# Preactivated dynamic convolution: the first image in another order, and four halves stored by groups

### Which function is being tuned?

```python
def _L0_conv_ref(x, w1, b1, wk, bk, b_adap, w_fuse, b_fuse):
    N, C, H, W = x.shape
    Cm = w1.shape[0]
    f = jax.nn.relu(_conv1x1(x, w1, b1))
    pooled = x.reshape(N, C, K, H // K, K, W // K).max(axis=(3, 5))
    g = jax.nn.relu(_conv1x1(pooled, w1, b1))
    W_dyn = wk[None, None, :, None, None] * g[:, :, None, :, :] + bk[None, None, :, None, None]
    y = lax.conv_general_dilated(f.reshape(1, N * Cm, H, W), W_dyn.reshape(N * Cm, Cm, K, K),
            window_strides=(1, 1), padding=((PAD, PAD), (PAD, PAD)),
            dimension_numbers=('NCHW', 'OIHW', 'NCHW'),
            feature_group_count=N).reshape(N, Cm, H, W) + b_adap[None, :, None, None]
    return _conv1x1(y, w_fuse, b_fuse)
def _gn(v, G=32, eps=1e-5):
    g = v.reshape(B_, G, C_ // G, H_, W_)
    m = jnp.mean(g, axis=(2, 3, 4), keepdims=True)
    s = jnp.var(g, axis=(2, 3, 4), keepdims=True)
    return ((g - m) / jnp.sqrt(s + eps)).reshape(v.shape)
# K = 3, PAD = 1
x = x + _L0_conv_ref(_gn(x), L0_conv_w1, L0_conv_b1, L0_conv_wk, L0_conv_bk, L0_conv_b_adap,
                     L0_conv_w_fuse, L0_conv_b_fuse)
```

### What does the change do?

- `rouse` takes a count and makes two units of four products for each; it is called once before TensorE's wait for `zbias` and once where it stood, and only the second call is followed by a wait, for both.
- In step 0 VectorE takes all three maxima of half 3 first, then the reference and the taps, then the totals of halves 2 and 3, and the pooled maxima; before, a part of the maxima stood behind the taps.
- In step 1 the statistics of image 1 stand behind the first group's product on TensorE and behind the second wait for a product on VectorE; before, ahead of the first.
- ScalarE's total for an even step stands behind `take_st` instead of ahead of `take_f`.
- SyncE issues loads 8 and 9 right behind stores 0 and 1; before, one store later each. No load stands behind store 2.
- The last four halves are stored by groups of a third, instead of the last two.

```diff
@@ -36,6 +36,7 @@
 
 
 GROUPS = 3
+GROUPED = 4
 GPIX = CPIX // GROUPS
 
 
@@ -197,7 +198,7 @@
 
 
         def stored(h):
-            return 16 * (h // SLOTS + (GROUPS if h >= STEPS - HALVES else 1))
+            return 16 * (h // SLOTS + (GROUPS if h >= STEPS - GROUPED else 1))
 
         block = ctx.enter_context(nc.Block())
 
@@ -230,11 +231,15 @@
                 load(h)
             with nc.allow_non_contiguous_dma(reason="the first pixel of each image"):
                 sp.dma_start(pixels[:], x_d.rearrange("n p w -> p n w")[:, :, 0]).then_inc(pixels_loaded, 16)
-            for h in range(STEPS - HALVES):
+
+
+            for h in range(STEPS - GROUPED):
                 store(h)
-                if 1 <= h and h - 1 + SLOTS < STEPS:
+                if h < HALVES:
+                    load(h + SLOTS)
+                elif HALVES < h and h - 1 + SLOTS < STEPS:
                     load(h - 1 + SLOTS)
-            for h in range(STEPS - HALVES, STEPS):
+            for h in range(STEPS - GROUPED, STEPS):
                 for g in range(GROUPS):
                     store_group(h, g)
             for h in range(STEPS - SLOTS, STEPS):
@@ -379,12 +384,15 @@
             square(2, 1)
             act.wait_ge(f_zeroed, 1)
             for t in range(STEPS):
-                if HALVES <= t and t + AHEAD - 1 < STEPS:
+                ahead = HALVES <= t and t + AHEAD - 1 < STEPS
+                if ahead and t % HALVES == 1:
                     total(t + AHEAD - 1)
                 take_f(t)
                 if t + AHEAD < STEPS:
                     square(t + AHEAD, 0)
                 take_st(t)
+                if ahead and t % HALVES == 0:
+                    total(t + AHEAD - 1)
                 if t + AHEAD < STEPS:
                     square(t + AHEAD, 1)
                 take_fields(t)
@@ -451,7 +459,7 @@
                 nc.vector.tensor_copy(tapw[:], tapw_ps).then_inc(tapw_ready, 1)
 
             def product(h, g):
-                wait(dve, c_summed, GROUPS * h + g + 1)
+                dve.wait_ge(c_summed, GROUPS * h + g + 1)
 
             def add(h, g):
                 part = group(h, g)
@@ -474,17 +482,26 @@
             strip_maximum(2, 2)
             for t in range(STEPS + 1):
                 n, k = t // HALVES, t % HALVES
-                ahead, c = t + AHEAD < STEPS, t >= 1
+                ahead = t + AHEAD < STEPS
+                if t == 0:
+                    for j in range(3):
+                        strip_maximum(3, j)
+                    take_ref(2)
+                    take_tapw(0)
+                    second_total(0)
+                    second_total(1)
+                    pool_maxima(1)
+                    continue
                 product(t - 1, 0)
-                if k == 1 and n + 1 < N:
+                if k == 1 and 1 < n + 1 < N:
                     take_stats(n + 1)
-                if c:
-                    add(t - 1, 0)
+                add(t - 1, 0)
                 if ahead:
                     strip_maximum(t + AHEAD, 0)
                 product(t - 1, 1)
-                if c:
-                    add(t - 1, 1)
+                if t == 1:
+                    take_stats(1)
+                add(t - 1, 1)
                 if ahead:
                     strip_maximum(t + AHEAD, 1)
                 product(t - 1, 2)
@@ -494,13 +511,9 @@
                     take_ref(n + 2)
                 if k == 0 and n < N:
                     take_tapw(n)
-                if c:
-                    add(t - 1, 2)
+                add(t - 1, 2)
                 if ahead:
                     strip_maximum(t + AHEAD, 2)
-                if t == 0:
-                    second_total(0)
-                    second_total(1)
                 if ahead and (t + AHEAD) % HALVES == 1:
                     pool_maxima((t + AHEAD) // HALVES)
 
@@ -526,13 +539,12 @@
                 last.then_inc(a_summed, 1)
 
 
-            def rouse():
-                for u in range(1):
+            def rouse(times):
+                for u in [0, 1] * times:
                     for q in range(CHUNKS):
                         last = nc.tensor.matmul(ab_ps[q * CM:(q + 1) * CM, u, 0:5 * WID], w1_sb[:, 0:CM],
                                                 x_sb[:, 0, 0:5 * WID], start=True, stop=True)
                 last.then_inc(roused, 1)
-                pe.wait_ge(roused, 1)
 
             def project(t):
                 pe.wait_ge(f_ready, NA * (t + 1))
@@ -602,11 +614,13 @@
             pe.wait_ge(ref_ready, 1)
             nc.tensor.matmul(zb_ps, wf_sb[:], vec_sb[0:CM, 3:4], start=True, stop=True
                              ).then_inc(zb_summed, 1)
+            rouse(1)
             pe.wait_ge(zb_ready, 1)
             sum_stats(0)
             pe.wait_ge(mean_ready, 1)
             sum_ref(1)
-            rouse()
+            rouse(1)
+            pe.wait_ge(roused, 2)
             pe.wait_ge(ref_ready, 2)
             sum_gates(0)
             pe.wait_ge(stw_ready, 1)
@@ -631,14 +645,18 @@
                     project(t)
 
                 wait(pe, c_added, GROUPS * (t - 1) + (1 if ab else 0))
-                if k == 1 and n + 1 < N:
+                if k == 1 and 1 < n + 1 < N:
                     pe.wait_ge(mean_ready, n + 2)
+                if t == 1:
+                    sum_stats(1)
                 if c:
                     conv_c(t - 1, 1)
                 if ab:
                     spread(t)
 
                 wait(pe, c_added, GROUPS * (t - 1) + (2 if ab else 1))
+                if t == 1:
+                    pe.wait_ge(mean_ready, 2)
                 if k == 1 and n + 1 < N:
                     sum_gates(n + 1)
                 if k == 0 and n + 2 <= REFS:
```

### What does the profiler show before the change?

One profiled execution on the slowest core, in us unless ns is written; L12 is line 12 of the kernel. 1 busy time (PEld: TensorE's weight loads), 2 busy tenths in 40 slices (PEclk: granted clock), 3 DMA queues, 4 the chain that ended last, 5 costly groups with the idle time before them and its releaser, 6 DMA issues.

```text
span 753.6 us, 14104 instructions
## 1 busy us (share of the span) xinstructions
PE 645.9 (86%) x5714; PEld 265.8 (35%) x5714; DVE 688.8 (91%) x555; ACT 576.1 (76%) x700; POOL 572.2 (76%) x420
## 2 busy tenths in 40 slices
PE   0779999988998988889988889888889888898994
PEld 0233333333433333333333333333333333333331
DVE  6579999999998999998998999989999989899865
ACT  6658888877797887788877788877778878779630
POOL 6767887888878898778788777788777779777510
PEclk9989999999999999999999999999999999999898
DMA  9966999999999999999999999999999999999559
GB/s 367 424 244 252 407 427 417 426 427 429 431 429 429 428 429 428 431 429 430 426 431 426 419 427 420 429 421 423 427 427 420 420 423 418 420 416 418 216 237 360
DMA packets 26736, 303.50 MB, mean 403 GB/s; under 512 B 6512, under 2 KB 9904, under 8 KB 10800
## 3 DMA queue, kind: packets, MB, share of 16 engines
q1 hardware_dynamic: 26528, 302.48, 95.6%
q10 hardware_dynamic: 144, 0.13, 0.1%
HBM read 151.60 MB, written 150.99 MB: 402 GB/s over the span
## 4 chain that ended last, share of the span: by engine, by line
DVE 48%; PE 22%; issue 13%; DMA 10%; POOL 3%; ACT 3%; SPq 0%; DVEq 0%; POOLq 0%; ACTq 0%
DVE x_sb L458 25%; DVE strip_max L419 20%; PE ab_ps L524 8%; PE c_ps L565 6%; DMA x_sb<-x_in 6%; PE ab_ps L542 5%; DMA x_out<-x_sb 4%; ACT f_sb L358 2%; POOL sums L270 2%; PE c_ps L591 1%; PE ab_ps L553 1%; DVE tapw L451 1%; DVE stats L411 1%; PE ab_ps L521 1%; DVE pooled L435 1%
## 5 line engine op out<-in xcount | busy, mean ns | idle before, releaser
L458 DVE SCALAR_TENSOR_TENSOR x_sb<-c_ps,zbias,x_sb 128x1536 f32<-128x1536 f32 x190 | 343.0, 1805 | 18.2 <-PE c_ps L565 17.0
L419 DVE TENSOR_REDUCE strip_max<-x_sb 128x3 f32<-128x1536 f32 x192 | 333.2, 1738 | 0.2 <-DMA x_sb<-x_in 0.2
L270 POOL TENSOR_TENSOR sums<-sums,x_sb 128x1152 f32<-128x1152 f32 x120 | 318.0, 2650 | 7.1
L336 ACT ACTIVATE squares<-x_sb,ref 128x2304 bf16<-128x2304 f32 x128 | 282.4, 2207 | 10.1 <-DMA x_sb<-x_in 9.7
L270 POOL TENSOR_TENSOR sums<-x_sb 128x1152 f32<-128x1152 f32 x60 | 159.1, 2652 | 98.5 <-DMA x_sb<-x_in 89.7
L565 PE MATMUL c_ps<-fields,tapw 32*128 32x384 f32 x1520 | 187.5, 546 | 11.2 <-DVE x_sb L458 10.7
L524 PE MATMUL ab_ps<-x_sb,w_fold 128*32 128x480 f32 (+2 forms) x1536 | 174.3, 583 | 2.2 <-ACT fields L370 0.5
L542 PE MATMUL ab_ps<-f_sb,stw 128*32 128x392 f32 x1152 | 143.3, 508 | 14.4 <-ACT f_sb L358 14.4
L553 PE MATMUL ab_ps<-s_sb,const_sb 32*128 32x384 f32 x1152 | 135.7, 482 | 0.6 <-ACT s_sb L365 0.6
L358 ACT ACTIVATE f_sb<-ab_ps,fbias 128x480 f32<-128x480 f32 (+1 forms) x192 | 118.1, 633 | 19.8 <-PE ab_ps L524 15.5
L349 ACT ACTIVATE sums<-sums 128x1152 f32<-128x1152 f32 x60 | 69.6, 1160 | 70.0 <-POOL sums L270 70.0
(11 more groups left out here) (49 smaller groups left out, 224.3 us busy)
## 6 DMA issues: line engine op xcount, KB each, us to landing
x_sb<-x_in SPq DMA_DIRECT2D x62, 2304.0 KB, 16.7
x_out<-x_sb SPq DMA_DIRECT2D x62, 2304.0 KB, 16.0
x_sb<-x_in SPq DMA_DIRECT2D x6, 768.0 KB, 8.5
x_out<-x_sb SPq DMA_DIRECT2D x6, 768.0 KB, 5.1
const_sb<-const_in SPq DMA_DIRECT2D x1, 352.5 KB, 10.5
const_sb<-const_in ACTq DMA_DIRECT2D x1, 128.0 KB, 5.1
w_sb<-w_in SPq DMA_DIRECT2D x1, 64.0 KB, 10.6
vec_sb<-vec_in SPq DMA_DIRECT2D x1, 2.5 KB, 10.8
```

Source lines behind the costliest of these rows:

```text
L270: nc.gpsimd.tensor_tensor(to, quarter(h, 0) if j == 1 else to, quarter(h, j), ALU.add).then_inc(summed, 1)
L336: nc.scalar.activation(squares[:], half(h)[:, j * QPIX:(j + 1) * QPIX], ACT.Square, bias=ref[:, m:m + 1], scale=-1.0, accum_out=stats_of(m ...
L419: nc.vector.tensor_reduce(strip_max[:, p, :], blocks, AX.XY, ALU.max).then_inc(maxed, 1)
L458: nc.vector.scalar_tensor_tensor(part, c_banks(h, g)[:, :, 0:GPIX], zbias[:], part, ALU.add, ALU.add).then_inc(c_added, 1)
```

### How fast was the old version?

| what | value |
|---|---|
| median of 3 runs | 751.42 us (750.68 to 753.61) |
| profiled execution, its own time | 755.62 us |
| span of the profile | 753.6 us |
| busy | PE 86%, DVE 91%, ACT 76%, POOL 76% |
| DMA | 303.50 MB, mean 403 GB/s |
| GB/s in slices 3 and 4 of 40 (37.7 to 75.4 us) | 244, 252 |
| GB/s in slices 38 to 40 | 216, 237, 360 |
| VectorE additions, x190 | 1805 ns each |
| VectorE strip maxima, x192 | 1738 ns each |

### What was expected?

The prediction took transfers to bound most of the run, with gains only where the DMA engines stand still and in the tail: 4.3 us for the first store plus 1.2 us at the end, 5.5 off 751.4, giving 746.0 us, range 741.5 to 750.0.

### Did it help?

The edit hardly moved the run time (-0.32%).

The changed kernel takes 749.45 us (median of 19 executions, 747.92 to 750.59) against 751.42 us (median of 19, 749.82 to 755.86). The ratio is 0.9968, with a 95% interval of 0.9957 to 0.9979: 2.0 us by the medians, faster, but within half a per cent. The recorded execution of the kernel before was a long one of its kind (755.62 us; its 19 times lie in two groups, twelve from 749.82 to 751.64 us and seven from 753.61 to 755.86), so the two spans, 753.6 and 748.2 us, differ by more (5.4 us) than the medians do.

What follows compares the result with a forecast made beforehand.

Steps and rivals of the forecast that it cites:

- The step that failed: Loads 8 and 9: move 9 MB forward, next load still behind the fourth store; saving is the computation's, not more.
- the gap: Stretch where the DMA engines stand still, 52 to 56 us before; forecast to return at the fourth store.
- its case for the other side: Early loads take bandwidth; gap at fourth store and TensorE low clock eat the gain: 753 us; slower given 0.05.
- The first image: Start: half 3's third maximum fits VectorE's wait, third addition at 52.4 instead of 56.72: 4.3 us for the first store.
- The second projection: First image, TensorE: 4.07 us at halved clock; some should go with less idling and more wake-up products.
- The transfers do bound the steady part: Most of the run: DMA share 1.00 at 424 GB/s, 11.1 us a half; change gains 0 in the steady part.
- ScalarE's total was put at 0: Steady part: the even total's other place takes a ScalarE wait off the path, but transfers bound it: 0.
- The stores by groups were put at 1.2 us: End: stores are queued, so storing halves 60 and 61 by thirds starts them earlier: about 1.2 us.

### Why was the prediction wrong?

The forecast was 746.0 us, 5.5 us less than before, and 749.45 us was measured, 2.0 us less.

- **The main cause: loads 8 and 9 right behind stores 0 and 1 cost 4.2 us.** With the loads' old order put back into the changed kernel it took 745.22 instead of 749.45 us. SyncE issues loads and stores in one order, and load 9 must wait for store 1 to land, as it goes into the same slot. Store 1 had to share the DMA engines with load 8 and took 13.4 us to land (issued at 61.35, load 9 issued at 74.75), where store 0 with nothing beside it took 7.3. Store 2 was ready at about 72 us, but stood behind load 9 and went out at 75.13; load 10, which waits for store 2, went out at 91.11 us, against 82.25 with the old order put back. In 72 to 76 us the DMA share was 0.30. By 104 us the kernel had moved 18.5 MB since 48 us and 20.2 MB with the old order, 3.9 us of transfers at 427 GB/s (up to 0.6 us of it is a head start of the one recorded execution). From there on the transfers set the pace: both moved 429 GB/s from 200 to 400 us.
- **It is the wait in SyncE's order, and not the bandwidth that an early load takes.** With load 8 left early and load 9 alone put behind store 2, the kernel took 745.51 us, 3.9 us less than the changed kernel. With the loads behind all of the first twelve stores kept early like these two it took 792.26 us: each half then took 15.4 us from load to load, at 305 GB/s instead of 428.
- **The step that failed** was the statement that the two early loads move 9 MB forward, that the gap then comes back at the fourth store, and that the saving is just that of the computation: 0 for the early loads, where they cost 4.2 us. The gap came at the third store instead, and was as good as gone at the fourth (DMA share 0.97 from 80 to 84 us, 1.01 from 84 to 88). The 9 MB were wrong as well: two loads of 2.36 MB are 4.7 MB. The step counted bytes and free DMA engines, and overlooked that the load's wait holds back the stores behind it in SyncE's order. The prediction named the early loads in its case for the other side, but as a taker of bandwidth; the stretch of low clock on TensorE that it feared beside that did not come (granted clock 1.00 from 48 to 104 us).
- **The first image was right in kind and about right in size.** The forecast moved the third addition of half 0 from 56.72 to 52.4 us (4.3 us) by a maximum fitted into a wait and totals taken before the first product. It came at 49.04. The first image's order and the wake-up products alone made the kernel 5.1 us faster (746.40 us, ratio 0.9932, 0.9911 to 0.9954, which is 3.5 to 6.7 us and holds the forecast's 4.3). The second projection, of which the forecast said that some of its 4.07 us at the halved clock should go, took 2.18 us. The rest of the 7.7 us is a slow start of the one recorded execution of before: its first projection took 4.12 us, where the changed kernel's took 2.20. In another recorded execution of the same start, that of the kernel before with a quarter of most stores left out, it took 2.20 us too, and the third addition started at 53.84, so 7.7 us is not the gain of every execution, and what the added wake-up products give is not shown.
- **The transfers do bound the steady part.** The DMA share is 1.00 at 421 GB/s from 400 to 600 us (before 1.00 at 424). With a quarter of most stores left out, the kernel before and the changed one took 720.24 and 714.63 us, 5.6 us apart instead of 2.0, and VectorE was busy 199.3 of 200 us in both. So the steady part's dips of the clock and waits come from the transfers, and the computation's gain is only worth what the loads let through.
- **ScalarE's total was put at 0**, and that held as far as can be seen: in the run with lighter stores the steady parts of both kernels are alike.
- **The stores by groups were put at 1.2 us.** The kernel with and without them and the moved total took 745.22 and 746.40 us; the times alone do not separate the two, and in the traces the part behind the last addition shrank from 6.9 to 5.3 us between these two, but only from 6.2 to 5.7 us between the kernel before and the changed one. So 1.2 us fits, but anything from 0.5 to 1.6 us would.

Where the 2.0 us come from: about 5 for the first image and 1.2 for the end, less 4.2 for the early loads. These are the steps from one kernel to the next, so that they add up to the whole says nothing for each of them.

### What carries over to other kernels?

Where one engine issues all transfers in order, a load that must wait for a store to land is a barrier for everything behind it. Put it behind the store of the *next* step, so that nothing that is due stands behind its wait: here moving the second of the two early loads one store later was worth 3.9 us and moving both 4.2 us, while loads kept early behind twelve stores instead of two cost 43 us more. The wait itself need not be gone for that. In the steady part of the kernel before, 200 to 600 us, SyncE still waited for stores to land ahead of its loads, but the stores behind them then had to wait for their additions anyway:

```profile
SPq L213 <- DVE x_sb L458: 208.1, 36, 6.9
SPq L209 <- DMA x_out<-x_sb: 169.0, 36, 6.1
```

Before moving a transfer forward, look in the trace not at when its slot comes free but at when the transfers behind it in that engine's order are due.

### What did the runs show of the hardware?

- A store of 2.36 MB that shared the DMA engines with a load took 13.4 us from issue until the load behind it could go, where a store with nothing beside it had landed after 7.3 us (issued at 50.86, the load behind it at 58.12, in the same trace). Over the whole run of the changed kernel the median store of a half took 16.0 us from issue to landing. So what a waiting issuer sees grew here with what else was in flight.
- Two traces of the same start had the first projection, 18 matmuls in the trace, at 4.12 and 2.18 us, with a granted clock of 1.00 in the rows of both (31 to 35 and 30 to 35 us). The same 18 took 4.14 us later in the first trace, where the clock reads 0.50 (48 to 52 us). So at the start of a trace the durations tell more than the clock's column. In all six recorded executions with the longer wake-up the first projection took 2.18 us by the timeline.
